# Inverse norms as exp(-0.5 ln) on ScalarE, table loads by hand, new instruction orders, and linear attention in one block

### What is the reference?

```python
x = x + attn_a(_layernorm(x), ...)      # linear attention, 16 heads of 8
x = x + ffn(_layernorm(x), ...)         # two transformer layers
x = x + attn_b(_layernorm(x), ...)      # time mixing
x = x + ffn(_layernorm(x), ...)

# attn_a
q = softplus(gelu(x @ q_w1.T + q_b1) @ q_w2.T + q_b2)
k = softplus(gelu(x @ k_w1.T + k_b1) @ k_w2.T + k_b2)
v, g = gelu(x @ v_w.T + v_b), gelu(x @ g_w.T + g_b)
...
# one transformer layer
q, k, v = split(shift_token(x) @ wqkv)
q = q / clip(norm(q), 1e-12) * qs       # per head of 64, the same for k
k = k / clip(norm(k), 1e-12) * ksc
q, k = rotary_xpos(q, k)
x = x + local_attention(q, k, v) @ wo   # softmax over windows of 64
h = layernorm(shift_token(x)) * lg + lb
a, g = split(h @ w1 + b1)
x = x + (a * gelu(g)) @ w2 + b2
```

### What does the change do?

The inverse norms move: GpSimd's `pow` on 128x16 goes, and ScalarE computes `exp(-0.5 ln(ss))` in two activations, with a wait between them. ScalarE's tables are now loaded by explicit calls: one set that holds both exp and ln, one for gelu, one for exp and tanh. In linear attention the two blocks become one. The two groups of 4 tiles use different PSUM banks, `-|x|` moves from ScalarE's Abs to one VectorE instruction, and exp and ln share one table. The order tables of both transformers are new, on every engine.

```diff
+GELU, EXP_LN, EXP_TANH = "gelu_and_others", "natural_log_exp_and_others", "exp_and_others"
+class Tables:
+    def __call__(self, name):
+        if name != self.loaded:
+            self.nc.scalar.preload_act_table_set(name)
+            self.loaded = name
...
 STEPS = {
-    8: ([0, 19, 35, 47, 70, 83, 106, 159, 225, 244, 279, 295, 317, 348, 369, 384],
-        [288, 312, 361, 433, 568, 600, 615, 648]),
+    8: ([0, 22, 48, 69, 94, 123, 171, 201, 316, 338, 364, 385, 413, 461, 486, 509],
+        [362, 423, 482, 569, 760, 778, 828, 872]),
...
         (gpsimd, transformer)
-            def norms(g):
-
-                pool_wait("ss_ready", at(g))
-                nc.gpsimd.tensor_tensor(f.rnorm[:, g % 4, :], f.ss[:, g % 4, :], mem.minus_half[:, 0:16],
-                                        ALU.pow).then_inc(sem["rnorm_ready"], 1)
...
         (vector, transformer)
             def sum_squares(g):
+                if g >= 4:
+                    dve_wait("ss_logged", at(g - 4))
                 dve_wait("squares_ready", at(g))
...
         (scalar, transformer)
+            def norms(g):
+                mem.tables(EXP_LN)
+                act_wait("ss_ready", at(g))
+                if g >= 4:
+                    act_wait("qk_normed", at(g - 4))
+                nc.scalar.activation(f.rnorm[:, g % 4, :], f.ss[:, g % 4, :], ACT.Ln).then_inc(sem["ss_logged"], 1)
+                act_wait("ss_logged", at(g))
+                nc.scalar.activation(f.rnorm[:, g % 4, :], f.rnorm[:, g % 4, :], ACT.Exp,
+                                     scale=-0.5).then_inc(sem["rnorm_ready"], 1)
             def exps(g, half):
+                mem.tables(EXP_LN)
...
             def gelu(q):
+                mem.tables(GELU)
...
         (linear attention)
+    def banks(i):
+        return ((mem.bank12[:, 0:512], mem.bank12[:, 512:1024], mem.bank3[:, :], mem.bank45[:, 0:512]),
+                (mem.bank67[:, 0:512], mem.bank67[:, 512:1024], mem.bank0[:, :], mem.bank45[:, 512:1024]))[i]
...
-    with nc.Block() as block:    (the second block of linear attention)
...
+            def minus_absolute(i):
+                flat = a.lin[:, i].rearrange("p a n c -> p (a n c)")
+                dve.wait_ge(sem["a_lin_ready"], i + 1)
+                nc.vector.scalar_tensor_tensor(out=a.log[:, i].rearrange("p a n c -> p (a n c)"), in0=flat, scalar=-1.0,
+                                               in1=flat, op0=ALU.mult, op1=ALU.min).then_inc(sem["a_abs"], 1)
...
             for i in range(NG):
-                act.wait_ge(sem["a_lin_ready"], i + 1)
-                nc.scalar.activation(a.log[:, i], a.lin[:, i], ACT.Abs).then_inc(sem["a_abs"], 1)
+                hidden(i)
+            for i in range(NG):
+                values(i)
+            mem.tables(EXP_LN)
+            for i in range(NG):
                 act.wait_ge(sem["a_abs"], i + 1)
-                nc.scalar.activation(a.log[:, i], a.log[:, i], ACT.Exp, scale=-1.0) \
-                    .then_inc(sem["a_exp"], 1)
+                nc.scalar.activation(a.log[:, i], a.log[:, i], ACT.Exp).then_inc(sem["a_exp"], 1)
...
+            def linears(i):
+                pe.wait_ge(sem["a_hidden_ready"], i + 1)
...
+            pe.wait_ge(*a_loaded)
+            transposes(0)
+            transposes(1)
+            products(0)
+            products(1)
+            linears(0)
+            linears(1)
```

More of the change, by code:

```diff
@@ L50, in __init__ @@
         self.ub = sb("u_b", [P, T, P])
+        self.tables = Tables(nc)
         self.ident = sb("ident", [P, P])
@@ L293, in _ @@
                 8: [
-                    (items, 185, norms), (items, 193, scale_qk), (groups, 0, low), (groups, 15, add_bias),
-                    (items, 181, clamp), (items, 229, scale_probs_1), (items, 178, rotated_sum),
-                    (groups, 13, rstd), (items, 233, scale_probs_0)],
-                5: [
-                    (groups, 63, add_bias), (items, 69, clamp), (items, 139, scale_probs_0), (items, 75, norms),
-                    (groups, 36, rstd), (items, 63, rotated_sum), (items, 79, scale_qk),
-                    (items, 131, scale_probs_1), (groups, 23, low)],
+                    (items, 222, rotated_sum), (items, 235, clamp), (items, 305, scale_probs_0),
+                    (items, 290, scale_probs_1), (groups, 65, add_bias), (items, 236, scale_qk),
+                    (groups, 4, low), (groups, 18, rstd)],
+                5: [
+                    (items, 68, clamp), (groups, 25, low), (items, 78, rotated_sum), (groups, 79, add_bias),
+                    (groups, 40, rstd), (items, 86, scale_qk), (items, 156, scale_probs_1),
+                    (items, 139, scale_probs_0)],
             }[s.count])
@@ L452, in _ @@
                 8: [
[L453 to L456, removed]
-                5: [
[L458 to L461, removed]
+                    (groups, 15, normalise), (groups, 0, stats), (items, 334, update),
+                    (items, 283, invert_sums_0), (items, 271, invert_sums_1), (items, 240, kT),
+                    (items, 196, rotate), (groups, 30, hnT), (items, 168, hT), (groups, 83, output),
+                    (items, 253, mask_and_max_1), (groups, 62, gate), (items, 212, sum_squares),
+                    (items, 253, mask_and_max_0)],
+                5: [
+                    (items, 0, hT), (groups, 46, gate), (items, 31, sum_squares), (items, 91, mask_and_max_0),
+                    (items, 27, rotate), (items, 155, update), (items, 75, kT), (groups, 7, normalise),
+                    (groups, 17, hnT), (items, 121, invert_sums_1), (items, 98, mask_and_max_1),
+                    (items, 105, invert_sums_0), (groups, 78, output), (groups, 0, stats)],
             }[s.count])
@@ L551, in _ @@
                 8: [
-                    (items, 225, oT), (items, 190, exps_0), (items, 212, pT_1), (items, 213, pT_0),
-                    (groups, 14, gelu), (items, 169, qT), (items, 178, values), (items, 180, exps_1),
-                    (items, 130, squares)],
-                5: [
-                    (items, 37, squares), (items, 156, oT), (groups, 59, gelu), (items, 88, qT),
-                    (items, 107, exps_0), (items, 147, pT_0), (items, 144, pT_1), (items, 113, exps_1),
-                    (items, 126, values)],
+                    (items, 265, pT_1), (items, 266, pT_0), (items, 237, exps_0), (groups, 18, gelu),
+                    (items, 187, norms), (items, 218, values), (items, 151, squares), (items, 219, exps_1),
+                    (items, 200, qT), (items, 277, oT)],
+                5: [
+                    (items, 125, exps_0), (items, 65, norms), (items, 40, squares), (items, 164, oT),
+                    (items, 97, qT), (items, 157, pT_1), (items, 129, values), (items, 154, pT_0),
+                    (groups, 65, gelu), (items, 135, exps_1)],
             }[s.count])
@@ L749, in _ @@
                 8: [
[L750 to L754, removed]
-                5: [
[L756 to L760, removed]
+                    (groups, 104, down), (items, 261, transpose_q), (items, 337, values_by_probs),
+                    (items, 210, queries_keys), (items, 188, transpose_u), (items, 324, transpose_probs_0),
+                    (items, 276, values), (items, 320, transpose_probs_1), (groups, 80, up_gate),
+                    (items, 354, out_proj), (items, 274, sims), (groups, 19, shift_rows),
+                    (groups, 49, transpose_hn), (items, 260, transpose_k), (groups, 82, up_value)],
+                5: [
+                    (groups, 64, up_value), (items, 176, out_proj), (items, 158, transpose_probs_1),
+                    (groups, 40, transpose_hn), (items, 17, transpose_u), (items, 125, values),
+                    (items, 150, transpose_probs_0), (groups, 54, up_gate), (items, 90, transpose_k),
+                    (items, 108, sims), (groups, 94, down), (items, 96, transpose_q), (groups, 20, shift_rows),
+                    (items, 38, queries_keys), (items, 164, values_by_probs)],
             }[s.count], issued)
@@ L846, in g_in, with linear @@
                 dve.wait_ge(sem["a_up_done"], i + 1)
-                nc.vector.tensor_tensor(a.g_in[:, i], mem.bank45[:, 0:512].rearrange("p (n c) -> p n c", c=P),
+                nc.vector.tensor_tensor(a.g_in[:, i], banks(i)[3].rearrange("p (n c) -> p n c", c=P),
                                         a.bias_row[:, 0].unsqueeze(1).to_broadcast([P, GROUP, P]),
                                         ALU.add).then_inc(sem["a_g_in_ready"], 1)
-            run_steps(NG, 1, [(0, xT), (-1, normalise), (1, g_in)], ahead=1)
+            def linear(i):
+                dve.wait_ge(sem["a_lin_done"], i + 1)
+                nc.vector.tensor_tensor(a.lin[:, i], linear_banks(i)[:, :].rearrange("p (a n c) -> p a n c", a=2, c=P),
+                                        a.bias_row[:, 1:3].unsqueeze(2).to_broadcast([P, 2, GROUP, P]),
```

(143 more changed lines are left out.)

15 lines of the change are left out of this document (11 added, 4 removed), and 4 rows, old and new, of the table STEPS.

### What does the profiler show before the change?

One profiled execution on the slowest core, in us unless ns is written; L12 is line 12 of the kernel. 1 busy time (PEld: TensorE's weight loads), 2 busy tenths in 40 slices (PEclk: granted clock), 3 DMA queues, 4 the chain that ended last, 5 costly groups with the idle time before them and its releaser, 6 DMA issues. The chain is left out here.

```text
span 648.1 us, 15949 instructions; the slowest of 8 cores (635.5 to 648.1 us)
## 1 busy us (share of the span) xinstructions
PE 476.2 (73%) x6394; PEld 346.4 (53%) x6394; DVE 403.5 (62%) x1043; ACT 295.3 (46%) x861; POOL 363.1 (56%) x407
## 2 busy tenths in 40 slices
PE   2456367999988988993997088888724769876795
PEld 1255134677855666782455066676511447753674
DVE  3023568777578887745543787974364676477754
ACT  0250017777445875820135444654201268427761
POOL 1700488995368999614233586510244977299931
PEclk9856567888899999996699558999757689988999
DMA  8910001110001010100000000000000011000110
GB/s 233 250 47 1 0 1 33 34 34 18 9 1 33 18 33 18 27 2 1 0 0 1 1 6 5 4 6 5 3 1 0 0 34 34 9 2 16 35 25 22
DMA packets 11114, 16.22 MB, mean 25 GB/s; under 512 B 2336, under 2 KB 6304, under 8 KB 10912
## 3 DMA queue, kind: packets, MB, share of 16 engines
q1 hardware_dynamic: 11040, 15.20, 9.0%
HBM read 8.57 MB, written 0.33 MB: 14 GB/s over the span
## 5 line engine op out<-in xcount | busy, mean ns | idle before, releaser
L626 PE MATMUL bank<-wqkv,hT 128*128 128x512 f32 x104 | 69.2, 802 | 21.7 <-DVE hT L318 15.6
L529 ACT ACTIVATE probs<-logits,neg_max 128x128 f32<-128x128 f32 x208 | 80.9, 394 | 6.4 <-DVE neg_max L332 6.2
L261 POOL TENSOR_TENSOR rot_c<-rot_c,rot_s 128x1024 f32<-128x1024 f32 x26 | 61.3, 2358 | 34.8 <-DVE rot_s L375 34.7
L256 POOL TENSOR_TENSOR rnorm<-ss,minus_half 128x16 f32<-128x16 f32 x26 | 76.3, 2934 | 1.3
L500 ACT ACTIVATE sq<-bank 128x1024 f32<-128x1024 f32 x26 | 26.5, 1021 | 95.2 <-PE bank L626 95.2
L238 POOL TENSOR_TENSOR probs<-probs,sums 128x512 f32<-128x512 f32 x52 | 53.8, 1041 | 14.8 <-DVE sums L344 14.8
L267 POOL TENSOR_TENSOR rot_c<-rot_c,rnorm 128x1024 f32<-128x1024 f32 x26 | 49.5, 1902 | 1.3
L626 PEld LDWEIGHTS bank<-wqkv,hT 128*128 128x128 f32 x104 | 23.2, 244 | 48.6 <-issue 29.0
L373 DVE TENSOR_TENSOR rot_c<-bank,rope 128x1024 f32<-128x1024 f32 x26 | 31.8, 1222 | 24.1 <-ACT sq L500 22.7
L717 PE MATMUL bank<-kT,qT 64*64 64x128 f32 x832 | 31.8, 295 | 15.2 <-ACT qT L514 10.4
L733 PE MATMUL bank<-hnT,w 128*128 128x256 f32 (+1 forms) x168 | 39.8, 376 | 2.6 <-DVE rot_s L375 2.5
(11 more groups left out here) (294 smaller groups left out, 1227.3 us busy)
## 6 DMA issues: line engine op xcount, KB each, us to landing
v<-v SPq DMA_DIRECT2D x48, 128.0 KB, 2.3
wqkv<-in_wqkv_dram SPq DMA_DIRECT2D x1, 1536.0 KB, 13.7
rope_raw<-in_rope_dram SPq DMA_DIRECT2D x1, 1024.0 KB, 8.6
w<-in_w_dram SPq DMA_DIRECT2D x1, 682.0 KB, 15.6
a_x<-in_x_own_dram SPq DMA_DIRECT2D x2, 256.0 KB, 4.4
x_res<-in_x_ring_dram SPq DMA_DIRECT2D x1, 512.0 KB, 11.5
wo<-in_wo_dram SPq DMA_DIRECT2D x1, 512.0 KB, 16.7
a_weights<-in_a_w_dram SPq DMA_DIRECT2D x1, 448.0 KB, 4.9
```

The source lines that it names most:

```text
L256: nc.gpsimd.tensor_tensor(f.rnorm[:, g % 4, :], f.ss[:, g % 4, :], mem.minus_half[:, 0:16], ALU.pow).then_inc(sem["rnorm_ready"], 1)
L261: nc.gpsimd.tensor_tensor(f.rot_c[:, g % 2], f.rot_c[:, g % 2], f.rot_s[:, g % 2], ALU.add).then_inc(sem["rot_summed"], 1)
L529: last = nc.scalar.activation(f.probs[:, g % 4, h, :], f.logits[:, g % 2, h, :], ACT.Exp, bias=f.neg_max[:, g % 4, h:h + 1], accum_out=f.s ...
L626: last = nc.tensor.matmul(mem.bank12[:, a * 512:(a + 1) * 512], f.hT[:, c0:c0 + P], mem.wqkv[:, s.layer(g), a * 512:(a + 1) * 512], start= ...
```

### How fast was the old version?

| | |
|---|---|
| time before, median of 3 | 655.24 us (655.16 to 655.97) |
| time of the profiled execution | 649.87 us |
| span of the profiled execution, slowest core (core 1) | 648.1 us |
| spans of the 8 cores | 635.5 to 648.1 us |
| mean granted clock of the two dies | 0.859 and 0.873 |
| PE, DVE, ACT, POOL busy (share of the span) | 73%, 62%, 46%, 56% |

### Did it help?

Run time went down by 5.4%.

The changed kernel takes 620.13 us (median of 4, 617.29 to 621.98) against 655.2 us for the kernel before on the same chip: a ratio of 0.946, 95% interval 0.937 to 0.956. The forecast was 631 us, range 617 to 646.

A forecast was written before the change was run, and what follows sets the result against it. GpSimd was taken to bound the transformers' full stretches, and a wait for its rope products linear attention. 655 - 17 - 2 - 10.5 gave about 626 us; with 5 us left for imperfect orders and lower clock, 631, range 617 to 646.

The forecast's parts named there:

- The full stretches shrink by 8 to 10% because GpSimd sheds 76 us: Both transformers: without the inverse norms, stretches with GpSimd over 85% busy, about 195 us, give 17 us; fills and drains 2.
- Linear attention ends 10 to 11 us earlier: Linear attention, one block: second layer's products start near 23 us, not 32.09; ln ends near 35, not 45.9.
- ScalarE's two small activations cost 0.5 us and stay below the others: Transformers: ScalarE gains two tiny activations an item, some 0.5 us by estimate, and stays less busy than the other engines.
- Table loads change little in the transformers: Transformers: table loads on ScalarE change little; no size given.
- 5 us for orders that fit imperfectly and for a lower clock: Whole kernel: 5 us held back for imperfectly fitting orders and a lower granted clock when TensorE is denser.
- The strongest opposite case: Transformers: misplaced norms on in-order ScalarE stall softmax and transposes; with lower clock, 13 us lost, about 658 us; slower 0.04.

### Why the time came out in the range, and for which reasons

**The main cause.** The transformers gained 18 us (10.6 and 7.5) because GpSimd was relieved of 26 powers of 2.93 us and, at the same time, every engine got an order that uses the room. Some 1.7 us of the 10.6 are owed to two cores of before at a lower clock: its six other cores take 225.9 us for the first transformer, the changed kernel 217.0. Neither half gains much by itself. With the old orders and the power replaced by an operation of 0.24 us, the kernel took 0.997 of the time before (0.993 to 1.000), 2.4 us less in the first transformer and nothing in the second. With the new orders and the power left on GpSimd it took 1.013 (1.008 to 1.017). In the second transformer no core of any run is ever granted the clock of 0.81. It takes 166.7 us before and 167.1 with the norms free. Four kernels that all have the new linear attention and tables by hand split the rest: 167.1 us with the old orders and the power on GpSimd, 168.7 with the norms on ScalarE under the old orders, 173.3 with the new orders and the power on GpSimd, and 159.2 with both.

**"The full stretches shrink by 8 to 10% because GpSimd sheds 76 us": the step that failed.** The size was near (17 + 2 us forecast, 18.1 measured), but in part by luck, since the reason was not enough. A busy share of 98% on GpSimd was read as the bound, and TensorE's slack, as the next engine, as what removing the bound would give. Each engine of this kernel gets its work in a fixed order, though, and under the old one the room was not used: with the power gone, GpSimd's waits grew by as much as its work fell (its wait before the rotation's sum from 17.3 to 35.7 us), and TensorE was busy 167.7 us of 210 instead of 167.3. The forecast had the new orders only as something that might fit badly. The gain needed them: from the first item of the first transformer to its sixteenth it is 153.1 us instead of 163.3, with the power gone alone 161.1, and TensorE is busy 179.95 us of the same stretch. One reading was off without effect: VectorE's slack from 220 to 240 us on core 1 is 2.9 us of 20, not 2.6.

**"Linear attention ends 10 to 11 us earlier": nearly right.** The second layer's products were to start behind the first's instead of waiting for GpSimd, with one table load less. It is 9.1 us. The second layer's products start at about 22 to 23 us, as forecast, and take less than the 6.84 us of the forecast, 3.74 us on all cores. What was missed is a VectorE pass of up to 5.7 us instead of 1.2. And of the 9.1 us only 5.7 hang on the single block and what was built with it (PSUM banks, `-|x|` on VectorE): with all that put back and all else kept, the next stage starts at 58.6 us, against 52.9 and 62.0. Of the other 3.4 us some 2.6 are table loads: not one but two of 1.28 us left the chain, as the one that remains is loaded while ScalarE waits for data.

**"ScalarE's two small activations cost 0.5 us and stay below the others": right.** They are 216 ns each. GpSimd waits 17.2 us for them between 100 and 280 us, but it is no longer the full engine.

**"Table loads change little in the transformers": right for the kernel as it is.** Of 17 loads 14 are left, and the three that went stood in linear attention and in time mixing. The 1.9 us that time mixing gained were not forecast; two loads of 1.28 us less stand in it. The statement hangs on loading by hand: with the loads left to the automatic placement 51 of them stand at the norms, 65.5 us of ScalarE, and the kernel takes 665 us (one execution) where before takes 646.

**"5 us for orders that fit imperfectly and for a lower clock": did not come, but the risk of the clock was real.** This, and 6 us of the 35 that no stage of the traces shows, is why the time lies 11 us below the 631 forecast. The changed kernel's mean granted clock is 0.876 over the cores of the profile, before 0.866. With linear attention changed alone, the stretch from 100 to 180 us is granted 0.81 on all eight cores, the first transformer takes 233.0 us, and of 9.2 us gained only 3.4 are left at the end. The strongest opposite case, ScalarE's order stalling every item, to 658 us, was not met in the changed kernel. With the table loads left automatic GpSimd waits 47.6 us for the norms of ScalarE from 100 to 260 us, where it waits 17.2 in the changed kernel: that is what it looks like.

**What stays open.** The changed kernel, and the same with linear attention back in two blocks, are granted 1.00 from 100 to 160 us. The four kernels that have the new linear attention but miss another part of the change (the orders, the move, both, or the hand-loaded tables) are granted 0.81 or less. Why was not tried; the single block goes with both. So in the first transformer part of the distance between them and the changed kernel is the clock, and only the second is free of it. Nor was it tried what the two failing combinations would take at full clock in the first transformer. Taking off the 7 us that cores of before show, as an estimate, leaves 228.5 and 234 us, still above 225.9; and against the kernel with the old orders, the power on GpSimd and the same low clock (233.0 us) they are slower too, 235.5 and 241.0. The new orders with a nearly free operation on GpSimd in place of the power were not run, so that the norms had to go to ScalarE, and not merely become cheap, is not shown. Nor does a run show why the new orders lose with the power in them. The changed kernel was not timed on the two chips of the experiments, where the kernel before is 9 us faster than on the first; its ratio there is not known. As an estimate, the 624.0 us of the kernel with two blocks less the 5.7 us of the stage would be 0.957 of 646.

### What carries over to other kernels?

In this kernel, whose engines run in hand-set orders, relieving the full engine gained next to nothing until the orders were made anew, and the new orders lost without the relief. So change the two together, and before crediting a cheaper operation put a nearly free one in its place, with the orders as they are, and see what that gives. Look at when the items start, from the first to the last, rather than at a busy share; the first few alone mislead. When ln and exp alternate on ScalarE, load the set that has both by hand, place the load where the engine waits anyway, and count the table loads in the profile.

### What did the hardware show that was not expected?

**VectorE waits for GpSimd.** The first `-|x|` in linear attention of the changed kernel reads two operands in SBUF while GpSimd multiplies the rope tables, in two operations of 4.6 us each that end at 29.51 us on core 5. It starts at 25.13 and ends at 30.60, 5.47 us instead of 1.23, so it ran when GpSimd had finished: 29.51 plus 1.1. On all eight cores it ends 1.08 or 1.09 us after GpSimd's second operation, whenever it started (25.11 to 26.45 us). The pass beside it that reads PSUM and a row, started at 23.87 while GpSimd multiplied as well, took its usual 1.23. The Trainium skill, page "SBUF — State Buffer", section "SBUF: two separate sides", says that a VectorE instruction with two SBUF inputs and a GpSimd one that reads SBUF take a shared pair of ports in turn, each for its whole length; the trace agrees in both points. The pass is 4.2 us longer for it, and ScalarE sits idle for 3.79 us before the exp that needs its result; on the other cores it is longer by 2.3 to 4.4 us.

**A third clock level, 0.81.** The traces hold three levels of the granted clock, 0.50, 0.81 and 1.00. With linear attention changed alone, 0.81 is held on all cores from 100 to 180 us, in every stretch of 20 us alike, while TensorE is busy 17.2 to 19.2 us of each 20; in the 40 us before, the clock stood between 0.55 and 0.76 in the mean. The Trainium skill, page "TensorE: Matmul & The Clock Gate", section "Seeing it yourself", has a limiter that takes a whole die to 13/16 of 2.4 GHz. The level agrees; the die does not: before, cores 0 and 1 stood at 0.81 from 120 to 180 us while cores 2 and 3 of the same die had 1.00. The lower clock cost those two cores about 7 us of the first transformer, 232.8 instead of 225.9.
